# Mixture-of-experts layer with a gated recurrence: returned rows loaded after a counted number of scatters, and x added before the sequences are turned

**Profile.** One profiled execution on the slowest core, in us unless ns is written; L12 is line 12 of the kernel. 1 busy time (PEld: TensorE's weight loads), 2 busy tenths in 40 slices (PEclk: granted clock), 3 DMA queues, 4 the chain that ended last, 5 costly groups with the idle time before them and its releaser, 6 DMA issues.

```text
span 153.3 us, 3740 instructions
## 1 busy us (share of the span) xinstructions
PE 133.9 (87%) x1183; PEld 129.9 (85%) x1183; DVE 90.7 (59%) x246; ACT 70.7 (46%) x150; POOL 90.3 (59%) x111
## 2 busy tenths in 40 slices
PE   6995898699999999999999999999999999993000
PEld 4993796599999999999999999999999999993000
DVE  0789975635666656566466476475574663536283
ACT  3379799435634643653643743653554533210000
POOL 8939106777777777787777777777724233242000
PEclk9999999999999999999999999999999999999655
DMA  4995663888889786889787867879986683101995
GB/s 146 235 309 134 273 189 111 262 271 258 248 193 301 219 286 182 247 241 250 238 278 197 274 239 222 284 202 222 204 275 239 175 233 117 34 17 40 292 343 180
DMA packets 21972, 33.20 MB, mean 217 GB/s; under 512 B 3425, under 2 KB 9570, under 8 KB 21826
## 3 DMA queue, kind: packets, MB, share of 16 engines
q1 hardware_dynamic: 18194, 25.18, 55.1%
q0 software_dynamic: 2496, 5.16, 12.0%
q10 hardware_dynamic: 1264, 2.64, 4.5%
HBM read 28.29 MB, written 4.67 MB: 215 GB/s over the span
## 4 chain that ended last, share of the span: by engine, by line
PE 74%; DMA 10%; DVE 9%; POOL 2%; issue 2%; SPq 1%; POOLq 0%; ACT 0%; DVEq 0%
PE bank L910 44%; PE bank L943 22%; DMA y_back_sb<-y_rows 4%; PE bank L918 3%; DMA xg<-xn_rows,index 2%; DMA xs<-in_L_attn_x_t_dram 2%; PE bank L820 2%; DVE y_back_sb L810 2%; PE bank L894 2%; DVE stats L561 2%; DMA y_rows<-yb,index 1%; POOL xg L421 1%; DVE moments L566 1%; PE bank L832 1%; POOL y_rows L427 1%
## 5 line engine op out<-in xcount | busy, mean ns | idle before, releaser
L910 PE MATMUL bank<-xgT,w_sb 128*128 128x128 f32 x624 | 76.2, 275 | 0.4 <-DVE xgT L720 0.4
L910 PEld LDWEIGHTS bank<-xgT,w_sb 128*128 128x128 f32 x624 | 72.8, 192 | 0.6 <-issue 0.6
L427 POOL DMA_INDIRECT y_rows<-yb,index x39 | 38.9, 997 | 26.4 <-DVE yb L735 18.8
L421 POOL DMA_INDIRECT xg<-xn_rows,index x39 | 38.7, 992 | 19.4 <-issue 10.7
L727 DVE TENSOR_TENSOR hT<-silu,bank 128x512 f32<-128x512 f32 x39 | 26.8, 687 | 36.0 <-PE bank L910 34.8
L943 PE MATMUL bank<-w_sb,hT 128*128 x312 | 41.3, 275 | 0.0
L943 PEld LDWEIGHTS bank<-w_sb,hT 128*128 128x128 f32 x312 | 38.0, 192 | 0.2 <-issue 0.2
L530 ACT ACTIVATE silu<-bank 128x512 f32<-128x512 f32 x39 | 23.3, 597 | 25.6 <-PE bank L910 25.6
L524 ACT ACTIVATE xgT<-bank 128x128 f32<-128x128 f32 x37 | 10.3, 278 | 31.9 <-PE bank L918 31.6
L735 DVE TENSOR_SCALAR yb<-bank,slot_share 128x128 f32<-128x128 f32 x39 | 13.7, 351 | 6.9 <-PE bank L943 6.4
L918 PE MATMUL bank<-ident,xg 128*128 128x128 f32 x39 | 10.7, 275 | 1.5 <-DMA xg<-xn_rows,index 1.5
(11 more groups left out here) (114 smaller groups left out, 111.8 us busy)
## 6 DMA issues: line engine op xcount, KB each, us to landing
w_sb<-in_L_ffn_w_dram SPq DMA_DIRECT2D x78, 256.0 KB
w_sb<-in_L_ffn_w_dram SPq DMA_DIRECT2D x4, 512.0 KB, 7.0
xn_rows<-xn ACTq DMA_DIRECT2D x1, 1040.0 KB
y_back_sb<-y_rows SPq DMA_DIRECT2D x4, 256.0 KB, 5.6
y_back_sb<-y_rows ACTq DMA_DIRECT2D x4, 256.0 KB, 6.0
out_dram<-y_back_sb SPq DMA_DIRECT2D x3, 256.0 KB, 3.4
xg<-xn_rows,index POOLq DMA_INDIRECT x39, 4.0
y_rows<-yb,index POOLq DMA_INDIRECT x39, 3.4
```

Source lines behind the costliest of these rows:

```text
L421: nc.gpsimd.indirect_dma_start(xg[:, j, :], None, xn_rows, bass.IndirectOffsetOnAxis(ap=index[:, b, 0:1], axis=0)).then_inc(gathered[j], 16)
L427: nc.gpsimd.indirect_dma_start(y_rows, bass.IndirectOffsetOnAxis(ap=index[:, b, 1:2], axis=0), yb[:, b % AHEAD, :], None).then_inc(scatter ...
L910: last = nc.tensor.matmul(out_ps[:, chunk], w13_sb[:, c % SETS, m, chunk], xgT[:, c % 2, :], start=True, stop=True)
```

**Timings so far.**

- median of 3 runs: 154.81 us (154.52 to 155.1)
- the profiled execution: 155.06 us, its span 153.3 us
- busy over the span: PE 87%, DVE 59%, POOL 59%, ACT 46%
- chain that ended last: PE 74%, DMA 10%, DVE 9%, POOL 2%
- DMA: 33.20 MB, mean 217 GB/s

**Reference program.**

```python
# x: (8, 256, 128) f32; 2048 tokens of 128; 8 experts, top 2; F = 512
xn = layernorm(x)
# recurrence over each of the 8 sequences, per channel:
#   diff = softplus(-xn*Wf) - softplus(-xn*Wi); h = exp-scan of the gates and of g(xn*Wh)
h = attn(xn)
probs = softmax(xn @ gate_w); w, idx = top_k(probs, 2); w = w / w.sum()
for i in range(8):
    wi = where(idx == i, w, 0).sum(-1)
    y = y + (silu(xn @ w1[i]) * (xn @ w3[i])) @ w2[i] * wi
return x + h + y
```

**Patch.**

- The number of blocks that hold rows is `first_block[0, E]`. VectorE works out, from it, how many of those blocks each buffer of `yb` serves, times 16 (`turns_needed`, three small operations in block 3, with constants from GpSimd). SyncE reads the four values into registers and waits for the scatters of those blocks, and no longer for all 39, before it loads the returned rows. The scatters of the last four blocks are waited for after the stores.
- `yb` has 4 buffers (HOME) in place of 16, so VectorE waits, ahead of result c, for scatter c - 4 in place of c - 16.
- SyncE issues all loads, in ten parts, first and second choices by turns; ScalarE issues none.
- x, turned to channels by partitions at the start (`xT`, now a buffer of its own), is added to each sequence beside the blocks (`with_x`). TensorE turns the sums, and the final additions read them from PSUM; the four additions `added` are gone.

```diff
+    HOME = 4
+
+    PARTS = [(q, q * NT // 4, NT // 4) for q in range(3)] + [(3, 3 * NT // 4, NT // 8), (3, 7 * NT // 8, NT // 8)]
...
-        xT = f_part
...
+        xT = sb("xT", [P, T])
-        base = xn[:, :, 0:D]
...
-        yb = sb("yb", [P, AHEAD, D])
+        yb = sb("yb", [P, HOME, D])
...
-            for b in range(NB - AHEAD, NB):
-                landed(sp, scattered, b)
-            for q in range(4):
-                y_load(sp, 0, q)
-            for n, (_, at, size) in enumerate(OUT_PARTS):
+
+            sp.wait_ge(home_ready, 1)
+            homes = [sp.value_load(home_at[0:1, j:j + 1], min_val=16, max_val=16 * (NB // HOME + 1))
+                     for j in range(HOME)]
+            for j in range(HOME):
+                sp.wait_ge(scattered[j], homes[j])
+            for w in range(len(PARTS)):
+                for k in range(TOP_K):
+                    y_load(sp, k, w)
+            for n, (_, at, size) in enumerate(PARTS):
...
+            for b in range(NB - HOME, NB):
+                landed(sp, scattered, b)
...
+            nc.gpsimd.iota(buffer_no[:, :], [[-1, HOME]], base=HOME - 1, channel_multiplier=0,
+                           allow_small_or_imprecise_dtypes=True).then_inc(buffer_no_ready, 1)
+            pool.wait_ge(buffer_no_ready, 1)
+            nc.gpsimd.tensor_scalar(buffer_no[:, :], buffer_no[:, :], 1.0 / HOME, -(HOME - 1) / (2 * HOME), ALU.mult,
+                                    ALU.add).then_inc(buffer_no_ready, 1)
...
-            for b in range(NB - AHEAD, NB):
-                landed(act, scattered, b)
-            for q in range(4):
-                y_load(act, 1, q)
...
-                landed(dve, scattered, c - AHEAD)
+                landed(dve, scattered, c - HOME)
...
-            def added(q):
-
-                dve.wait_ge(h_ps_ready, q + 1)
-                tiles = slice(q * QT, (q + 1) * QT)
-                nc.vector.tensor_tensor(base[:, tiles, :], h_ps[q].rearrange("p (t d) -> p t d", d=D), xs[:, tiles, :],
-                                        ALU.add).then_inc(base_ready, 1)
+            def with_x(r):
+
+                dve.wait_ge(h_seq_ready, r + 1)
+                x_seq = xT[:, r * S:(r + 1) * S].rearrange("d (h p) -> d h p", h=2)
+                nc.vector.tensor_tensor(x_seq, by_tile(h_seq[:, r, :]), x_seq, ALU.add).then_inc(with_x_ready, 1)
+
+            def turns_needed():
+
+                dve.wait_ge(buffer_no_ready, 2)
+                nc.vector.scalar_tensor_tensor(out=turns[:, :], in0=bcast(first_block[0:1, E:E + 1], [[0, HOME]]),
+                                               scalar=1.0 / HOME, in1=buffer_no[:, :], op0=ALU.mult, op1=ALU.add
+                                               ).then_inc(turns_step, 1)
+                dve.wait_ge(turns_step, 1)
+                nc.vector.tensor_scalar(turns[:, :], turns[:, :], ROUND, -ROUND, ALU.add, ALU.add
+                                        ).then_inc(turns_step, 1)
+                dve.wait_ge(turns_step, 2)
+                nc.vector.tensor_scalar(home_at[:, :], turns[:, :], 16.0, None, ALU.mult).then_inc(home_ready, 1)
...
+                if beside(c, 5) is not None:
+                    with_x(beside(c, 5))
+                if c == FIRST + 1:
+                    turns_needed()
...
-            for q in range(4):
-                added(q)
-            dve.wait_ge(base_ready, 4)
-            for n, (q, at, size) in enumerate(OUT_PARTS):
+            for n, (q, at, size) in enumerate(PARTS):
                 tiles = slice(at, at + size)
+                with_h = h_ps[q].rearrange("p (t d) -> p t d", d=D)[:, at - q * QT:at - q * QT + size, :]
+                dve.wait_ge(h_ps_ready, q + 1)
                 for k in range(TOP_K):
...
-            pe.wait_ge(h_seq_ready, B)
+            pe.wait_ge(with_x_ready, B)
```

More of the change, by code:

```diff
@@ L145, in mixed_layer @@
         passed = sb("passed", [P, E])
+        buffer_no = sb("buffer_no", [1, HOME])
+        turns = sb("turns", [1, HOME])
+        home_at = sb("home_at", [1, HOME], I32)
         expert_at = sb("expert_at", [1, NB], I32)
@@ L250, in mixed_layer @@
         expert_step = sem("expert_step")
+        buffer_no_ready = sem("buffer_no_ready")
+        turns_step = sem("turns_step")
+        home_ready = sem("home_ready")
         expert_ready = sem("expert_ready")
@@ L261, in mixed_layer @@
         h_seq_ready = sem("h_seq_ready")
+        with_x_ready = sem("with_x_ready")
         h_ps_ready = sem("h_ps_ready")
-        base_ready = sem("base_ready")
         gathered = [sem(f"gathered{j}") for j in range(AHEAD)]
@@ L272, in mixed_layer @@
         yb_ready = sem("yb_ready")
-        scattered = [sem(f"scattered{j}") for j in range(AHEAD)]
-        y_back = [[sem(f"y_back{k}_{q}") for q in range(4)] for k in range(TOP_K)]
+        scattered = [sem(f"scattered{j}") for j in range(HOME)]
+        y_back = [[sem(f"y_back{k}_{w}") for w in range(len(PARTS))] for k in range(TOP_K)]
         first_added = sem("first_added")
@@ L283, in mixed_layer @@
         NCONST = 13
-        OUT_PARTS = [(q, q * QT, QT) for q in range(3)] + [(3, 3 * QT, QT // 2), (3, 3 * QT + QT // 2, QT // 2)]
         def need(eng, what, c):
@@ L311, in x_load, with y_load @@
             eng.dma_start(in_pairs(xs, q), x_rows[:, 2 * q:2 * q + 2]).then_inc(x_in[q], 16)
-        def y_load(eng, k, q):
+        def y_load(eng, k, w):
+            _, at, size = PARTS[w]
             rows = y_rows[k * T:(k + 1) * T, :].rearrange("(p t) d -> p t d", p=P)
-            eng.dma_start(y_back_at[k][:, q * QT:(q + 1) * QT, :], rows[:, q * QT:(q + 1) * QT, :]
-                          ).then_inc(y_back[k][q], 16)
+            eng.dma_start(y_back_at[k][:, at:at + size, :], rows[:, at:at + size, :]).then_inc(y_back[k][w], 16)
         def flat(tile):
@@ L368, in _ @@
                              ).then_inc(out_stored, 16)
-            sp.wait_ge(out_stored, 16 * len(OUT_PARTS))
+            for b in range(NB - HOME, NB):
+                landed(sp, scattered, b)
+            sp.wait_ge(out_stored, 16 * len(PARTS))
         @block.gpsimd
@@ L427, in scatter @@
                 nc.gpsimd.indirect_dma_start(
-                    y_rows, bass.IndirectOffsetOnAxis(ap=index[:, b, 1:2], axis=0), yb[:, b % AHEAD, :], None
-                ).then_inc(scattered[b % AHEAD], 16)
+                    y_rows, bass.IndirectOffsetOnAxis(ap=index[:, b, 1:2], axis=0), yb[:, b % HOME, :], None
+                ).then_inc(scattered[b % HOME], 16)
             pool.wait_ge(index_ready, 1)
@@ L731, in result @@
                 need(dve, y_ps_ready, c)
-                landed(dve, scattered, c - AHEAD)
+                landed(dve, scattered, c - HOME)
                 need(dve, slot_share_ready, c)
-                nc.vector.tensor_scalar(yb[:, c % AHEAD, :], y_ps[c % 2], slot_share[:, c % AHEAD:c % AHEAD + 1], None,
+                nc.vector.tensor_scalar(yb[:, c % HOME, :], y_ps[c % 2], slot_share[:, c % AHEAD:c % AHEAD + 1], None,
                                         ALU.mult).then_inc(yb_ready, 1)
@@ L799, in _ @@
             result(NB - 1)
-            for q in range(4):
-                added(q)
-            dve.wait_ge(base_ready, 4)
-            for n, (q, at, size) in enumerate(OUT_PARTS):
+            for n, (q, at, size) in enumerate(PARTS):
                 tiles = slice(at, at + size)
+                with_h = h_ps[q].rearrange("p (t d) -> p t d", d=D)[:, at - q * QT:at - q * QT + size, :]
+                dve.wait_ge(h_ps_ready, q + 1)
                 for k in range(TOP_K):
-                    dve.wait_ge(y_back[k][q], 16)
+                    dve.wait_ge(y_back[k][n], 16)
                     if k == 1:
                         dve.wait_ge(first_added, n + 1)
-                    nc.vector.tensor_tensor(y_back_at[0][:, tiles, :], (base, y_back_at[0])[k][:, tiles, :],
+                    nc.vector.tensor_tensor(y_back_at[0][:, tiles, :], (with_h, y_back_at[0][:, tiles, :])[k],
                                             y_back_at[k][:, tiles, :], ALU.add
@@ L947, in turn_seq @@
             def turn_seq(q):
-                for n in range(QT):
-                    r, t = 2 * q + n // 2, n % 2
-                    last = nc.tensor.transpose(h_ps[q][:, n * P:(n + 1) * P], by_tile(h_seq[:, r, :])[:, t, :],
+                for t in range(q * QT, (q + 1) * QT):
+                    last = nc.tensor.transpose(h_ps[q][:, (t % QT) * P:(t % QT + 1) * P], xT[:, t * P:(t + 1) * P],
                                                ident[:, :])
```

**Predicted.** The prediction took TensorE to bound the kernel while blocks run, with the change acting in the tail. From 154.8 us it took 5.8 off for the earlier tail and added 0.3 for four buffers: about 149.3 us, range 147.4 to 152.2.

**After the run.** Faster: a run takes 3.9% less time than it did.

| | median, us | span of the profiled execution, us | over before |
|---|---|---|---|
| before | 154.87 (154.52 to 155.1) | 153.3 | |
| after | 148.62 (148.29 to 149.57) | 147.8 | 0.9614, interval 0.957 to 0.9657 |

The kernel became 6.25 us faster. Now and then one execution is slow as a whole, by some 2%: such executions count in the medians of this document and not in the ratios, and two of the medians of changed kernels would be a little lower without them (156.15 for the 156.33 us of e1, 148.63 for the 148.67 us of e6).

A forecast was written before the change was run, and what follows sets the result against it.

The forecast's parts named there:

- the mechanism forecast: In the tail, loads wait only for the last scatter of a block with rows, and so start 5.5 us sooner.
- the case of 35 blocks: If 35 blocks hold rows, TensorE's turning in the tail bounds the further gain to about 1 us more.
- its central case of 36: 36 blocks hold rows, estimated as likeliest; loads wait for block 35's scatter and start near 135.2, not 140.7.
- The forecast's sum: Whole kernel: 154.8 - 5.8 + 0.3, about 149.3 us, for 36 blocks that hold rows.
- The last 0.3 us of the sum: Four `yb` buffers delay VectorE by up to 1 us in the first blocks; TensorE feels perhaps 0.3 us.

The follow-up runs named there:

- e1: The changed kernel with four blocks added to the count, so the loads wait for all 39 scatters: 156.33 us, ratio 1.0084.
- e6: The changed kernel as it is, timed and profiled once more: 148.67 us, ratio 0.9614, profile span 146.7 us.

**Why the prediction was right.**

The forecast was 149.3 us with a range of 147.4 to 152.2; the change took the kernel from 154.87 to 148.62 us.

- **Main cause.** The loads of the returned rows started 8.1 us earlier, at 132.59 in place of 140.70 us, because they no longer waited for the scatters of the four empty blocks. With the wait for all 39 blocks put back and the rest of the change kept, the kernel took 156.33 us, so the counted wait is worth 7.7 us in the changed kernel, more than the whole gain of 6.25 us. That was the mechanism forecast, and it is shown.
- **Where the gain is capped.** Of the 8.1 us the span kept 6.6 (153.3 to 146.7), because TensorE's turning of the sequences, and no longer the loads, is what the first addition waits for: it comes at 137.81 us, 0.64 us after the turning begins, and came at 144.61 before. The forecast said this for the case of 35 blocks, with about 1 us more gain than in its central case of 36: 148.3 us by that, and 148.62 was measured.
- **Luck in the central number.** The forecast's sum was for 36 blocks: a scatter (block 35) that lands in 3.4 us, loads from 135.2 us, and a first addition held back to 139.1 us, 149.3 us in all. The input fills 35. With the count raised by one, so that the loads waited for 36, the kernel took 149.77 us, close to the sum but by other terms: the scatter landed within 2.3 us, the loads started at 134.23 us, the first addition was not held back (138.21 us), and the third pair of additions waited 1.16 us for its rows, for which the sum had nothing. Two errors of about 1 us went against each other.
- **What the trace of before could tell of the count.** These are scatters 34, 35 and 36 there (the duration of the issue, then the time to landing), and the busy time of each engine, granted clock, DMA share and GB/s from 128 to 130 us, when scatter 34 was issued:

```profile
L427 POOL DMA_INDIRECT y_rows<-yb,index x1: 968/968/968, 128.9 to 128.9; - x1
DMA to landing us min/median/max: 3.8/3.8/3.8
```

```profile
L427 POOL DMA_INDIRECT y_rows<-yb,index x1: 971/971/971, 131.8 to 131.8; - x1
DMA to landing us min/median/max: 2.3/2.3/2.3
```

```profile
L427 POOL DMA_INDIRECT y_rows<-yb,index x1: 967/967/967, 134.4 to 134.4; - x1
DMA to landing us min/median/max: 2.2/2.2/2.2
```

```profile
128.00:130.00 2.00, 2.00 (x20) 2.00 (x19) 0.37 (x2) 0.87 (x2) 0.97 (x1) 1.00 0.00 0
```

Scatter 34, the last with rows, took 3.8 us to land with the DMA engines idle when it was issued, and scatters 35 and 36 took 2.3 and 2.2 us. It is a weak hint: scatter 33, of a full block, landed in 2.3 us too. The Trainium skill, DMA: Bandwidth & Descriptors, section "Anatomy of one DMA — SWDGE (gpsimd) path", gives a fixed cost of about 2.0 us, most of it the receipt of the write. The 2.2 and 2.3 us agree with that total, the 3.8 us do not, and no run here shows how it is made up.
- **x beside the blocks.** The forecast said that moving x off the end is worth nothing by itself and lets an earlier load be used. Both halves are shown. With x moved and four buffers, but all 39 scatters awaited and the loads on two queues, the kernel took 155.27 us (ratio to before 1.0014, interval 0.9989 to 1.0039); with the counted wait but x at the end it took 150.7 us, 2.1 us above the changed kernel. VectorE's 2.5 us of additions were hidden under the wait for the loads before (it sat idle for 4.05 us after them); with the counted wait and x at the end they stand in the chain of waits, between the turning and the first returned rows.
- **The price of four buffers.** The forecast had up to 1 us of waiting on VectorE and 0.3 us on TensorE. VectorE waited 0.2 us in one profile and 3.6 us in another, once for 2.9 us, and from the first gather to the last scatter the time did not grow (114.57 us before, 114.23 and 114.37 after), and TensorE was busy for 101.00 of the 101 us from 35 to 136 us in all three. The last 0.3 us of the sum are thus not found in the traces. With 16 buffers and constants in place of counting the kernel took 147.93 us, 0.7 us less, with intervals that touch or overlap and a profile of the same span: whether something up to about 1 us is paid stays open.
- **One queue for ten loads.** The forecast said that this should cost little. It holds in the changed kernel only because its loads start early: the third pair arrives just in time (its additions begin 1.45 and 1.56 us after those of the second pair, and 1.40 us after them where 16 buffers and constants are used). With all 39 blocks awaited the kernel took 156.33 us on one queue and 155.27 us on two, and the third pair of additions waited 1.37 us and 0.41 us; the traces place 0.6 us of that 1.1 us at the third pair, and the rest is not explained. With one block more in the count 1.16 us of that wait came back. So there is hardly any slack: to gain more in this tail, as an argument that no run tried, the turning and the third pair of loads would have to move together.

**What to carry to other kernels.**

A wait for a fixed worst case at the end of a data-dependent loop can be cut to the real count with a few tiny operations and a register wait (their price, under about 1 us, is not settled here); its worth is the time between the last item that counts and the last item, up to the next engine that ends last (8.1 us of earlier loads gave 6.6 us here). Work that is free because it hides under a wait stops being free when the wait is shortened, so move it in the same step: here 2.1 us of the gain hung on it, and moving it alone was worth nothing. When several transfers follow each other into a chain of additions, look at the last pair that is awaited and not only at the first: with a start 1.2 us later the first addition did not move, and the kernel's 1.1 us more came from the third pair.

**What the runs showed of the hardware.**

- Scatters of 128 rows that all go to a dump area landed in 2.2 to 2.3 us in the kernel before, and one of a block with 20 rows of tokens and 108 dump rows in 3.8 us, with the DMA engines quiet when each was issued. The six scatters of blocks with rows before it took 2.3 to 4.0 us (median 3.4). Where the returned rows were being loaded at the same time, in the changed kernel again, the scatters of the last three empty blocks took 4.7 to 6.0 us; this kernel awaits them only after the stores. What makes the differences was not tried.
- TensorE's first products can stay slow for longer. In all eight profiles the first four products of 128x128 f32, at 4.2 to 4.4 us, took 0.93 to 1.09 us together. In seven of them every group of four from 7.6 us on took 0.60 us. In the eighth, the first profile of the changed kernel, a group of four at 8.16 us still took 1.06 us and the one at 10.00 us took 0.60, and the blocks began 1.6 us later. The granted clock of that stretch is shown as 1.00 all the same, in the busy time by stage of after, 6 to 9 us:

```profile
6.00:9.00 3.00, 3.00 (x16) 3.00 (x15) 2.97 (x22) 0.93 (x3) 2.44 (x1) 1.00 1.05 292
```

- Only 16 products fit in there, where the kernel before has 29 with the same 1.00. So a granted clock of 1.00 in the profile does not prove full speed; the count of products in a stretch tells more. One execution with a slow start also makes a profile's span a poor measure of a change of 1 us: a second profile of the same kernel was 1.1 us shorter.
